# A new order of steps behind the last exponentials of a gated cross-attention kernel, with some rows of the norms on GpSimd

### Which function is being tuned?

```python
x = x + tanh(g_xattn[0]) * attn0(layernorm(x), ctx, ctx)      # 16 heads of width 8, softmax, then @ Wo + bo
x = x + tanh(g_ffn[0])   * moe0(layernorm(x))
x = x + tanh(g_xattn[1]) * attn1(layernorm(x), ctx, ctx, side) # one head of width 128
x = x + tanh(g_ffn[1])   * moe1(layernorm(x))

def moe0(x):   # hidden 512, E = 8, TOPK = 2
    logits = silu(x @ rw1 + rb1) @ rw2 + rb2
    k_logits, k_index = top_k(logits, 2);  k_prob = softmax(k_logits)
    for e in range(8):
        we = sum(where(k_index == e, k_prob, 0.0), axis=-1)
        out += we[:, None] * (silu(x @ w1[e] + b1[e]) @ w2[e] + b2[e])

def attn1(x, ctx, side):
    Q, K, V = x @ Wq.T + bq, ctx @ Wk.T + bk, ctx @ Wv.T + bv
    att = Q @ K.T * 128 ** -0.5 + (beta_risk + beta_prio - beta_impl) * side
    return softmax(att) @ V

def moe1(x):
    gate = softmax(x @ w_gate.T);  the two largest of it weigh the experts
    out = sum_e weight_e * (gelu(x @ W1[e] + b1[e]) @ W2[e] + b2[e])
```

### Which lines change?

The steps behind the last exponentials of the first attention are written out as a list, in place of the helper that put each "down" a fixed number of experts behind its "up". Second products stand later and unevenly, and the steps of the second attention are interleaved otherwise. ScalarE's load of the Silu table stands ahead of the last two weighings; the copy of the last unit's output from PSUM goes from ScalarE to VectorE. Five of the norms' last steps (subtract the mean, multiply by the root) go from VectorE to GpSimd, and GpSimd adds the value bias to the residual in a step of its own ("bias_in"), for which "out1" now waits. The constants ROUTER_AT and LAGS go.

```diff
@@ -90,7 +88,7 @@
 FIRST_TILE = {(UNITS - 3, 0): [("norm", "m0", (0,))], (UNITS - 3, 4): [("root", "m0", (0,))],
               (UNITS - 2, 5): [("finish", "m0", (0,))], (UNITS - 2, 6): [("turn", "m0", (0,))],
               (UNITS - 1, 0): [("router", 0)], (UNITS - 1, 1): [("router_tanh", 0)], (UNITS - 1, 2): [("silu", 0)],
-              (UNITS - 1, 6): [("down", 0, -1, 0), ("tanh", 0), ("pick", 0, 0)]}
+              (UNITS - 1, 6): [("down", 0, -1, 0)]}
 
 
 def attention0(splits):
...
@@ -119,30 +117,8 @@
     return steps
 
 
-def experts(ups, lag, beside):
-
-    steps = []
-    apart = sum(FIRST_TILE.values(), []) + [step for more in beside.values() for step in more]
-
-    def down(k):
-        l, e, r = ups[k]
-        pick = [("pick", l, r)] if e == 0 and ("pick", l, r) not in apart else []
-        return pick + [("down", l, e, r)] + ([("tanh", r)] if e < 0 else [])
-
-    for k, up in enumerate(ups):
-        steps += [("up",) + up + (c,) for c in range(HC)]
-        steps += beside.get(k, [])
-        if k >= lag:
-            steps += down(k - lag)
-        if k:
-            steps.append(("halve",) + ups[k - 1])
-        steps += beside.get(k + 0.5, [])
-    steps.append(("halve",) + ups[-1])
-    return steps, [x for k in range(len(ups) - lag, len(ups)) for x in down(k)]
-
-
 def program():
-    both, parts, last = tuple(range(QT)), range(len(CHUNKS)), UNITS - 1
+    both, parts = tuple(range(QT)), range(len(CHUNKS))
     splits = [("split", n) for n in range(len(SPLITS))]
     steps = [("warm", 24, 0), ("norm", "q", both), ("root", "q", both), ("finish", "q", both), ("turn", "q", both), ("keys0", 0), ("query0",)]
     steps += [("keys0", n) for n in parts[1:]] + [("values", 0, 0), ("values", 0, 1)]
...
@@ -153,36 +129,63 @@
         steps += [step] + beside.get(n, [])
     ahead = maxima(1)[:AHEAD]
     steps += ahead[:3] + [("values", 1, 0), ("put_max", 0)] + ahead[3:] + [("values", 1, 1)]
-    steps += attention0(splits)
-
-    steps += [("weigh", last, PAIRS - 1), ("keep_out", last), ("silu_table",)]
-    qk = lambda k: [("qk", k, c) for c in parts] + [("max1", k)]
-    order = [(0, e, r) for r in range(QT) for e in range(EXPERTS)]
-    order.insert(ROUTER_AT, (0, -1, 1))
-    ups, downs = experts(order, LAGS[0], {
-        0: [("turn_out", last // 2)], 1: [("turn_attn", 1)], 2: [("project", 1), ("norm", "m0", (1,))], 3: [("root", "m0", (1,))],
-        3.5: [("turn_we", 0, 0)], 4.5: [("finish", "m0", (1,))], 5.5: [("bias2", 0, 0)], 6.5: [("turn", "m0", (1,))],
-        10.5: [("norm", "a1", (0,))], 11.5: [("root", "a1", (0,)), ("pick", 0, 1)], 12.5: [("finish", "a1", (0,))],
-        14: [("turn", "a1", (0,)), ("turn_we", 0, 1)], 15: [("query1", 0), ("bias2", 0, 1)],
-        15.5: [("qk", 0, 0)], 16: [("qk", 0, 1)], 16.5: [("qk", 0, 2), ("qk", 0, 3), ("max1", 0)]})
-    steps += ups + [("exp1", 0, c) for c in parts] + downs
-    steps += [("norm", "a1", (1,)), ("root", "a1", (1,))] + [("turn_p", 0, c) for c in parts]
-    steps += [("weigh1", 0, 0), ("sum1", 0), ("finish", "a1", (1,)), ("turn", "a1", (1,)), ("weigh1", 0, 1), ("query1", 1)]
-    steps += [("weigh1", 0, 2), ("out1", 0), ("norm", "m1", (0,)), ("root", "m1", (0,))] + qk(1) + [("finish", "m1", (0,))]
-    steps += [("exp1", 1, c) for c in parts] + [("turn", "m1", (0,)), ("turn_p", 1, 0), ("turn_p", 1, 1), ("gate", 0)]
-    steps += [("turn_p", 1, 2), ("turn_p", 1, 3), ("sum1", 1), ("exp_gate", 0), ("weigh1", 1, 0)]
-    order = [(1, e, r) for r in range(QT) for e in range(EXPERTS)]
-    ups, downs = experts(order, LAGS[1], {
-        0: [("weigh1", 1, 1)], 1: [("weigh1", 1, 2), ("pick", 1, 0), ("out1", 1)],
-        2.5: [("norm", "m1", (1,))], 3.5: [("root", "m1", (1,))], 4: [("finish", "m1", (1,))], 5: [("turn_we", 1, 0)],
-        6: [("turn", "m1", (1,)), ("bias2", 1, 0)], 7: [("gate", 1)], 8: [("exp_gate", 1)], 10: [("pick", 1, 1)],
-        13: [("turn_we", 1, 1)], 15: [("bias2", 1, 1)]})
-    return steps + ups + downs
+    steps += attention0(splits)[:-2]
+
+    up = lambda l, e, r: [("up", l, e, r, c) for c in range(HC)]
+    return steps + [
+        ("silu_table",), ("down", 0, -1, 0), ("weigh", 7, 5), ("weigh", 7, 6), ("keep_out", 7), ("tanh", 0), ("pick", 0, 0),
+        *up(0, 0, 0), ("turn_out", 3),
+        *up(0, 1, 0), ("turn_attn", 1), ("halve", 0, 0, 0),
+        *up(0, 2, 0), ("project", 1), ("norm", "m0", (1,)), ("halve", 0, 1, 0), ("halve", 0, 2, 0), ("root", "m0", (1,)),
+        *up(0, 3, 0),
+        *up(0, 4, 0), ("turn_we", 0, 0), ("down", 0, 0, 0), ("halve", 0, 3, 0),
+        *up(0, 5, 0), ("down", 0, 1, 0), ("halve", 0, 4, 0),
+        *up(0, 6, 0), ("finish", "m0", (1,)), ("down", 0, 2, 0), ("turn", "m0", (1,)), ("halve", 0, 5, 0), ("down", 0, 3, 0),
+        *up(0, 7, 0), ("bias2", 0, 0), ("halve", 0, 6, 0),
+        *up(0, -1, 1), ("down", 0, 4, 0),
+        *up(0, 0, 1), ("halve", 0, 7, 0), ("halve", 0, -1, 1), ("down", 0, 5, 0),
+        *up(0, 1, 1), ("down", 0, 6, 0),
+        *up(0, 2, 1), ("halve", 0, 0, 1), ("down", 0, 7, 0), ("norm", "a1", (0,)), ("halve", 0, 1, 1), ("root", "a1", (0,)),
+            ("finish", "a1", (0,)), ("bias_in", 0),
+        *up(0, 3, 1), ("down", 0, -1, 1), ("tanh", 1), ("pick", 0, 1), ("halve", 0, 2, 1),
+        *up(0, 4, 1), ("turn", "a1", (0,)), ("down", 0, 0, 1),
+        *up(0, 5, 1), ("down", 0, 1, 1), ("query1", 0), ("halve", 0, 3, 1),
+        *up(0, 6, 1), ("down", 0, 2, 1), ("halve", 0, 4, 1), ("qk", 0, 0), ("halve", 0, 5, 1), ("turn_we", 0, 1), ("qk", 0, 1),
+        *up(0, 7, 1), ("qk", 0, 2), ("qk", 0, 3), ("down", 0, 3, 1), ("max1", 0), ("exp1", 0, 0), ("halve", 0, 6, 1), ("exp1", 0, 1),
+            ("bias2", 0, 1), ("halve", 0, 7, 1), ("down", 0, 4, 1), ("exp1", 0, 2), ("down", 0, 5, 1), ("down", 0, 6, 1), ("exp1", 0, 3),
+            ("down", 0, 7, 1), ("norm", "a1", (1,)), ("root", "a1", (1,)), ("sum1", 0), ("turn_p", 0, 0), ("finish", "a1", (1,)),
+            ("turn_p", 0, 1), ("turn_p", 0, 2), ("turn_p", 0, 3), ("weigh1", 0, 0), ("turn", "a1", (1,)), ("weigh1", 0, 1),
+            ("query1", 1), ("weigh1", 0, 2), ("out1", 0), ("norm", "m1", (0,)), ("qk", 1, 0), ("qk", 1, 1), ("root", "m1", (0,)),
+            ("qk", 1, 2), ("finish", "m1", (0,)), ("qk", 1, 3), ("turn", "m1", (0,)), ("max1", 1), ("exp1", 1, 0), ("exp1", 1, 1),
+            ("gate", 0), ("exp1", 1, 2), ("exp1", 1, 3),
+        *up(1, 0, 0), ("turn_p", 1, 0),
+        *up(1, 1, 0), ("turn_p", 1, 1), ("bias_in", 1), ("turn_p", 1, 2), ("weigh1", 1, 0), ("sum1", 1), ("exp_gate", 0), ("pick", 1, 0),
+            ("turn_p", 1, 3),
+        *up(1, 2, 0), ("weigh1", 1, 1), ("halve", 1, 0, 0), ("halve", 1, 1, 0),
+        *up(1, 3, 0), ("halve", 1, 2, 0), ("weigh1", 1, 2), ("out1", 1),
+        *up(1, 4, 0), ("down", 1, 0, 0), ("norm", "m1", (1,)), ("halve", 1, 3, 0), ("halve", 1, 4, 0), ("turn_we", 1, 0),
+            ("root", "m1", (1,)), ("finish", "m1", (1,)),
+        *up(1, 5, 0), ("down", 1, 1, 0),
+        *up(1, 6, 0), ("down", 1, 2, 0), ("halve", 1, 5, 0), ("turn", "m1", (1,)),
+        *up(1, 7, 0), ("bias2", 1, 0), ("halve", 1, 6, 0), ("down", 1, 3, 0), ("gate", 1),
+        *up(1, 0, 1), ("down", 1, 4, 0), ("halve", 1, 7, 0), ("down", 1, 5, 0), ("halve", 1, 0, 1),
+        *up(1, 1, 1), ("down", 1, 6, 0), ("exp_gate", 1),
+        *up(1, 2, 1), ("halve", 1, 1, 1),
+        *up(1, 3, 1), ("pick", 1, 1), ("down", 1, 7, 0), ("halve", 1, 2, 1),
+        *up(1, 4, 1),
+        *up(1, 5, 1), ("down", 1, 0, 1), ("turn_we", 1, 1), ("halve", 1, 3, 1), ("down", 1, 1, 1),
+        *up(1, 6, 1), ("halve", 1, 4, 1), ("halve", 1, 5, 1), ("down", 1, 2, 1),
+        *up(1, 7, 1), ("bias2", 1, 1), ("halve", 1, 6, 1), ("down", 1, 3, 1), ("down", 1, 4, 1), ("halve", 1, 7, 1), ("down", 1, 5, 1),
+            ("down", 1, 6, 1), ("down", 1, 7, 1),
+    ]
 
 
 ON_A = {"keys0", "turn", "query0", "s1", "s1_rest", "turn_out", "turn_attn", "project", "down", "turn_we",
         "bias2", "query1", "qk", "router", "gate"}
 ON_B = {"keys1", "values", "put_max", "s2"}
+
+
+FINISH_ON_POOL = [("finish", "m0", (1,))] + [("finish", what, (r,)) for what in ("a1", "m1") for r in range(QT)]
 
 
 def ring_of(step):
...
@@ -352,7 +355,7 @@
         out_stored = sem("out_stored")
         warm_set, zeroed, q_zeroed, half_set = (sem(n) for n in ("warm_set", "zeroed", "q_zeroed", "half_set"))
         w_scaled, lo_ready = sem("w_scaled"), sem("lo_ready")
-        out1_done = sem("out1_done")
+        out1_done, bv_added, bv_gated = sem("out1_done"), sem("bv_added"), sem("bv_gated")
         router_tanh, router_halved = sem("router_tanh"), sem("router_halved")
         hid_hi, hid_lo = sem("hid_hi"), sem("hid_lo")
         a_full, a_done = sem("a_full"), sem("a_done")
...
@@ -466,6 +469,16 @@
 
                         pool.dma_start(packs[1][0][:, 2 * DIM:3 * DIM], io["second"][:, 2 * DIM:3 * DIM]).then_inc(wv0_in, 16)
                         pool.dma_start(packs[2][0][:, :], io["rest"]).then_inc(rest_in, 16)
```

(29 more changed lines are left out.)

### What does the profiler show before the change?

One profiled execution on the slowest core, in us unless ns is written; L12 is line 12 of the kernel. 1 busy time (PEld: TensorE's weight loads), 2 busy tenths in 40 slices (PEclk: granted clock), 3 DMA queues, 4 the chain that ended last, 5 costly groups with the idle time before them and its releaser, 6 DMA issues.

```text
span 177.2 us, 5527 instructions; the slowest of 8 cores (173.3 to 177.2 us)
## 1 busy us (share of the span) xinstructions
PE 159.6 (90%) x2240; PEld 109.5 (62%) x2240; DVE 144.0 (81%) x357; ACT 115.3 (65%) x251; POOL 113.4 (64%) x103
## 2 busy tenths in 40 slices
PE   7697999999999999899986799795999969989994
PEld 5453364455454545454543698794868659969993
DVE  1579988997989998999759768879977676688994
ACT  3073349887788877797987496587276083858860
POOL 2429209999999999999999557375111104687650
PEclk9999999999999999999999789999999988999999
DMA  5945599997523453230000000000000000000000
GB/s 107 202 125 125 156 322 337 292 320 246 175 37 154 119 181 112 76 115 0 6 4 0 0 4 0 4 4 2 0 4 0 2 0 4 0 4 0 4 19 15
DMA packets 4968, 14.50 MB, mean 82 GB/s; under 512 B 1056, under 2 KB 2160, under 8 KB 4912
## 3 DMA queue, kind: packets, MB, share of 16 engines
q1 hardware_dynamic: 4192, 13.09, 24.2%
q0 software_dynamic: 464, 0.87, 2.2%
q10 hardware_dynamic: 288, 0.20, 0.6%
HBM read 12.40 MB, written 0.13 MB: 71 GB/s over the span
## 4 chain that ended last, share of the span: by engine, by line
PE 65%; DVE 18%; ACT 7%; issue 5%; POOL 2%; DMA 2%; DVEq 0%; POOLq 0%; ACTq 0%
PE pO L756 13%; PE pA L804 9%; PE pB L742 8%; PE pA L711 8%; PE pB L786 7%; PE pO L847 4%; PE pB L675 3%; DVE mxp L980 3%; DVE probs L1027 2%; ACT staging L592 2%; DMA xin<-in_x 2%; PE pA L835 2%; DVE rz L1038 2%; ACT probs L579 2%; DVE sc L1078 2%
## 5 line engine op out<-in xcount | busy, mean ns | idle before, releaser
L980 DVE TENSOR_REDUCE mxp<-pA 128x1 f32<-128x512 f32 x96 | 59.7, 683 | 3.3 <-PE pA L711 2.4
L579 ACT ACTIVATE probs<-pB 128x1024 f32<-128x1024 f32 (+1 forms) x56 | 53.6, 964 | 11.5 <-PE pB L742 11.0
L592 ACT ACTIVATE staging<-pB,rest 128x128 f32<-128x128 f32 x132 | 36.9, 377 | 15.8 <-PE pB L786 15.8
L510 POOL TENSOR_SCALAR probs<-staging 128x512 f16<-128x512 f32 x33 | 25.1, 766 | 22.6 <-ACT staging L592 20.4
L756 PE MATMUL pO<-probs,vst 128*9 128x128 f32 (+1 forms) x832 | 33.0, 274 | 1.0 <-ACT probs L579 0.7
L804 PE MATMUL pA<-w2hi,probs 128*128 128x128 f16 (+1 forms) x264 | 26.7, 218 | 1.5 <-DVE probs L1027 1.3
L1027 DVE SCALAR_TENSOR_TENSOR probs<-staging,probs 128x512 f16<-128x512 f32 x33 | 25.6, 778 | 2.6 <-POOL probs L510 2.2
L786 PE MATMUL pB<-y16hi,w1hi 128*128 128x128 f16 x132 | 24.8, 225 | 0.9 <-ACT staging L592 0.9
L756 PEld LDWEIGHTS pO<-probs,vst 128*9 128x9 f32 (+1 forms) x832 | 17.2, 89 | 13.5 <-issue 5.4
L711 PE MATMUL pA<-kst,qst 64*128 64x512 f16 x96 | 23.7, 381 | 2.0 <-DMA qst<-sc 1.1
L786 PE MATMUL pB<-y16lo,w1hi 128*128 128x128 f16 x132 | 24.7, 224 | 0.0
(11 more groups left out here) (168 smaller groups left out, 258.4 us busy)
## 6 DMA issues: line engine op xcount, KB each, us to landing
staging<-in_w_split SPq DMA_DIRECT2D x9, 768.0 KB, 8.0
sc<-in_side SPq DMA_DIRECT2D x2, 800.5 KB, 15.1
ctxT<-in_ctxT SPq DMA_DIRECT2D x3, 256.0 KB, 6.0
kst<-khi SPq DMA_DIRECT2D x6, 100.1 KB, 6.8
staging<-in_w_split SPq DMA_DIRECT2D x1, 528.0 KB, 5.5
staging<-in_w_split SPq DMA_DIRECT2D x1, 516.0 KB, 3.5
staging<-in_w_split SPq DMA_DIRECT2D x1, 512.0 KB, 3.5
rest<-in_rest POOLq DMA_DIRECT2D x1, 429.5 KB, 4.9
```

The lines of the kernel that those rows point to most:

```text
L510: pool.tensor_scalar(hid16[k][0], hid[k], HID_SCALE[l], 0.0, ALU.mult, ALU.add).then_inc(hid_hi, 1)
L579: act.activation(halves[0], halves[1], ACT.Exp, scale=SIDE_SCALE ** 2 * HD ** -0.5).then_inc(b_done, 1)
L592: last = act.activation(hid[(n - 1) % HIDS][:, cols], bank[:, cols], ACT.Silu if l == 0 else ACT.Gelu, scale=UNSCALE, bias=rb1[:, c:c + 1] ...
L980: v.reduce_max(mxp[i % 2][:, h, c:c + 1], bank[:, 0:CHUNKS[c][1]], axis=AX.X).then_inc(a_done, 1)
```

### How long did it take before?

| | |
|---|---|
| time, median of 3 | 179.04 us (178.53 to 179.49) |
| the profiled execution, time | 178.98 us |
| its span, slowest core (of 173.3 to 177.2) | 177.2 us |
| TensorE busy | 159.6 us (90%) |
| VectorE busy | 144.0 us (81%) |
| ScalarE busy | 115.3 us (65%) |
| GpSimd busy | 113.4 us (64%) |
| chain that ended last | TensorE 65%, VectorE 18%, ScalarE 7%, issue 5% |

### What was predicted before the run?

TensorE was taken to set the time behind the last exponentials. Gains of 1.5, 1.0 and 0.3 us sum to 2.8; less 0.5 for new waits, 2.3 us off 179.0 gives 176.7 us, range 174.8 to 178.9.

### Did it help?

New time over old: 0.9851, so faster.

The changed kernel takes 176.70 us in the median (175.92 to 176.94, 4 runs), the one before, on the same chip, 179.08 us. The ratio is 0.9851, with a 95% interval of 0.9814 to 0.9887; the ratio of the two medians, 0.9867, lies within it. The times in this document are medians of all executions of a kernel, while ratios leave out the few executions in which the cores of one die ran longer at a lower clock. The profiled execution took 176.56 us; its span is 174.7 us on the slowest core, against 177.2 us.

The account below looks back on a forecast made before the run.

Parts of the forecast that it names:

- TensorE sets the time, and only its waits can be won: Behind the last exponentials TensorE, busy 74 to 87% up to 125 us, bounds the kernel; no product is removed, only gaps shrink.
- The router's wait for its low half: TensorE's largest single wait, 2.08 us, was to stay, since TensorE's order at that place is unchanged.
- Two groups of first products in the wait at 140 to 145 us: Two groups now stand ahead of the second tile's transposes, in a gap of 1.68 us; claimed gain 1.0 us.
- Half of the 3.14 us idle in 105 to 125 us: Sooner activations and second products set back one expert or more were to remove half TensorE's idle time there: 1.5 us.
- The norm rows on GpSimd: Saves a hop to VectorE's queue but queues behind GpSimd's halves; 0.3 of 0.88 us idle in 155 to 160 us.
- The way to the other side: Hidden buffers free later, norms behind GpSimd's halves delay first products: 2.8 us eaten, 0.9 added, 179.9 us; slower chance 0.09.

### Why was the prediction right, and where it was not?

The forecast was 176.7 us within 174.8 to 178.9, from 2.3 us less; measured were 176.70 us, from 179.08 us. The faster time has two causes of about the same size. The new order of the steps ahead of the first tile's add of the second attention, alone, is worth 0.8%; the new order behind that add, alone, 0.6%; their sum is the measured 1.5%. Behind the add the cause is shown. TensorE now has first products to run around 140 to 145 us, where it used to stand 1.31 us for a norm row that VectorE makes behind the second tile's maxima and 0.29 us for that tile's exponentials, and its clock does not fall there any more. With the first products of only two experts put back behind that place, and nothing else changed, the kernel took 178.14 us, a ratio of 0.9988 to the kernel before: the whole gain was gone. That is the price within this order, not this step's share of the gain. Ahead of the add the size of the gain is shown, and that it is no matter of the clock (cores at full clock became 1.2 us shorter, and as many as before, 5.0 of 8, were below it), but not the step that makes it.

**TensorE sets the time, and only its waits can be won.** The count of matmuls is the same, 2240, and the time went down without one less of them. But the idle time of the profile, from which the forecast was added up, is not where the gain shows. On a core that kept the full clock before and after, the stretch from the router's low half to the last add became 2.2 us shorter (77.2 to 75.0), while TensorE's recorded idle time in it went only from 8.28 to 8.08 us and its recorded busy time from 69.26 to 67.24 us. A modelled end of a matmul can hide short stands. The router's wait for its low half was forecast to stay and did: 2.19 us, before 2.08.

**Two groups of first products in the wait at 140 to 145 us, 1.0 us.** Right in mechanism, and the part of the list that holds them gave 1.1 us alone (0.6% of 178.31). But the price was read from idle time only, and the term that makes most of it was left out: the granted clock. Before, the clock fell within 140 to 150 us on 3 of 8 cores (0.83 of full over that stretch, that is, part of it at the lower of its two levels, 1.2 instead of 2.4 GHz). The stretch from the router's low half to the last add took 78.4 us on those and 77.2 us on the others, so a fall costs 1.2 us, and the slowest core was one of them. After the change it fell there on no core; with the two groups put back, on all eight. Over the timed executions, the new order behind the add, alone, left 1.9 of 8 cores below full clock instead of 5.0, and shortened the cores at full clock by only 0.3 us. This agrees with what the Trainium skill says in "TensorE: Matmul & The Clock Gate", part 1: a block watches how busy the array has been lately and gates its clock to half when it finds it idle.

**Half of the 3.14 us idle in 105 to 125 us, 1.5 us, by sooner activations and later second products.** The size came out by luck; the reasons did not hold. The order ahead of the first tile's add gave 1.5 us alone (0.8%), together with its norm rows on GpSimd. But with Silu's table loaded late again, so that the first Silu starts 1.6 us later, the ratio is 0.9849 against 0.9851: the sooner activations bring nothing, although that load stood on the chain that ended last. And with the first mixture's second products back at three experts behind, the ratio is 0.9877 (0.9819 to 0.9935), not to be told from the whole change; on cores that kept their clock behind 105 us the tail was even shorter, 74.4 to 74.9 us against 75.0 and more. Also, the idle time did not go. On the slowest core it is 2.32 us after (10 - 9.62 and 10 - 8.06), but part of that drop is a slower clock; on a core at full clock before and after, TensorE is idle for 3.13 us before and 3.15 us after in the 18 us that begin 10 us behind the start of the low half. Its waits for VectorE's low halves (1.7 us over the whole stretch to the last add) fell to 0.2 us, and its waits for norm rows rose from 2.2 to 3.7 us. What is left for this part is the sooner transpose of the second tile's rows, the interleaving of the second attention, and the place of the rows on GpSimd. Which of them makes the 1.5 us was not run and stays open.

**The norm rows on GpSimd, 0.3 us.** This is the step that was wrong. It was taken for a small term of its own that adds to the others. In the new order, taking the five rows and the bias back to VectorE cost 2.7% (1.0118 against 0.9851, 180.26 us); in the old order, giving them to GpSimd cost 1.3% (180.20 us). The term has no size by itself, not even a sign. The new order asks for some rows right behind their root, which GpSimd makes: on GpSimd the row follows in the same queue, 0.80 us; on VectorE the queue stands for the root, and row and bias took 0.75 and 0.65 us there, with every later step held up. In the old order the row stands an expert behind the root, amid halves: on GpSimd its 0.80 us then hold up the high halves, for which VectorE waited 5.3 us instead of 2.4. With three of VectorE's rows moved later in the new order about a third of the loss came back (1.0032), so the queue's order is part of it but not all; in that kernel 7.8 of 8 cores were below full clock, with the whole change 3.8.

**The way to the other side.** The danger named was that second products that come later fill the six hidden buffers, and that norm rows on GpSimd hold up first products. Part of it is there, only smaller than what was won. TensorE waited 3.7 us in all for GpSimd's rows, the longest 1.56 us, where it had waited 2.2 us for VectorE's. And with the second products at three experts behind, cores at full clock spanned 171.6 us instead of 172.4, so holding them back does cost something there (that kernel also made one norm an expert sooner); whether by the buffers, no run shows. In the old order the rows on GpSimd, among the halves, made the kernel slower than before.

So the sum came out exact while its terms did not, which is luck: one term brought nothing by the reason given, one left out the clock, and one was an interaction and not a saving.

### What carries over to other kernels?

Where an engine has a wait that another engine's chain sets, put independent work ahead of the waiting step in its queue, and price the wait with the granted clock of all cores, not of one: the wait of TensorE that was harmless on five cores cost the other three, the slowest among them, 1.2 us more. Compare cores that kept their clock with each other, and count apart how many lost it: the two halves of this change won time in these two different ways. Do not take recorded idle time for all that an order can win. A step that moves to another engine has no price apart from its place in that engine's queue: ask what stands behind it there, and what it waits for. And a load on the chain that ended last need not be worth its length: putting this one later by over a microsecond cost nothing.

### What did the runs show of the hardware?

The same work of VectorE and GpSimd can take longer when the two run together. GpSimd's row over 128x128 took 0.79 us beside small instructions of VectorE and 1.35 us beside VectorE's low half; VectorE's low half took 0.68 us or, beside GpSimd's high halves, up to 1.13 us. Timeline of the whole change, core 4:

```profile
109.27 1.35 POOL L475 TENSOR_SCALAR y<-xres,mv,rst 128x128 f32<-128x128 f32 x1
...
120.55 0.79 POOL L475 TENSOR_SCALAR y<-xres,mv,rst 128x128 f32<-128x128 f32 x1
...
109.34 0.68 DVE L1040 SCALAR_TENSOR_TENSOR probs<-staging,probs 128x512 f16<-128x512 f32 x1
...
122.70 1.13 DVE L1040 SCALAR_TENSOR_TENSOR probs<-staging,probs 128x512 f16<-128x512 f32 x1 [0.59 <-POOL probs L523]
```

The Trainium skill says in "SBUF — State Buffer", section "SBUF: two separate sides", that a shared pair of ports is an exclusive lock between GpSimd and, among others, VectorE instructions with two inputs in SBUF, such as the low half, while GpSimd reads SBUF, and that whichever starts first holds it for its whole instruction. The low half of 1.13 us, which began amid GpSimd's high halves, fits that. The row of 1.35 us does not by its recorded starts: it began first, at 109.27 against 109.34 us, and it was the longer one. The profile's times on GpSimd are rough, and no run here separates the port from other reasons.

The clock can fall without any long wait in the records. In the kernel before it fell within 140 to 150 us on three cores and not on the other five, with the same order of steps. The longest wait of TensorE there, on core 2, which kept its clock, and on core 1, whose clock fell:

```profile
140.27 0.30 PE L688 MATMUL pA<-second,y 128*128 128x128 f32 x1 [1.31 <-DVE y L936]
```

```profile
142.97 0.30 PE L688 MATMUL pA<-second,y 128*128 128x128 f32 x1 [1.31 <-DVE y L936]
```

The cores begin the stretch at different times, but a later start does not by itself bring the fall: with the router's low half at 96.07 us one core kept its clock, with 95.04 us another lost it. What decides it on a core these runs don't show.
